# Five PSUM banks for the dense work behind the last score, a split output product, and a reordered prologue

### Which function is being tuned?

```python
# layer 0, x: (4, 256, 256), ctx: (4, 512, 256)
q, k, v = x @ Wq + bq, ctx @ Wk + bk, ctx @ Wv + bv      # heads split off
attn = softmax(q @ k.T * 8 ** -0.5 + mask)
x = layernorm(attn @ v @ Wo + bo + x) * gamma + beta
# layer 1
y = layernorm(x) * ln1_w + ln1_b
q, k, v = y @ q_w + q_b, ctx @ k_w + k_b, ctx @ v_w + v_b
attn = softmax(where(keymask, q @ k.T * 16 ** -0.5, -big))
h = attn @ v @ cproj_w + cproj_b + x
y = layernorm(h) * ln2_w + ln2_b
out = h + gelu(y @ fc_w + fc_b) @ proj_w + proj_b        # 256 -> 1024 -> 256
```

### What does the change do?

From slot 387 on the three score banks join the two misc banks, and a new operation takes the bank of the five that was taken longest ago. Between slots 288 and 416 a small operation (m, o) is placed only where its bank is counted free by its own slot, no longer by the next; p and y hold their bank one slot longer in this count. p0 and p1 of the third batch are placed behind w1 of the last batch, and the last batch's y2 (transposes behind the final norm) comes after three of the eight products of that p1, no longer ahead of them. Each pair of products of p0 waits only for the gelu of its own f, where all of p0 and p1 waited for all four. At the start the load of wq0 moves from ScalarE's queue to SyncE's, the columns of biases are loaded ahead of their copies, and the identity gets a semaphore of its own, so that GpSimd's first work on the columns does not wait for it; 31 warm products become 8, a wait until the first parts are written, and 14. While the first slots run, warm products are also placed in slots that hold nothing but m.

```diff
-COLD, WARM = 9, 31
+COLD, WARM = 9, (8, 14)
+BEFORE_LN = 3
...
-                 "p": lambda: [...] + [((f"p{i}", b), 0) for i in range(int(n[1]))], "c0": lambda: []}
+                 "p": lambda: [...] + [((f"p{i}", b), 0) for i in range(int(n[1]))] + ([(("w1", B - 1), 0)] if b == B - 2 else []), "c0": lambda: []}
...
     def next_bank(busy):
-        if busy is not None:
+        if k >= SLOTS + SR:
+            return next(b for b in recent if busy is None or b != bank_of[busy])
+        if busy is not None and bank_of[busy] < 2:
             return 1 - bank_of[busy]
...
-        bank_free[bank_of[op]] = used[op] + (1 if op[0] in ("f0", "f1", "f2", "f3") else 2) + (... 2 if op[0] in ("o", "c0") else 0)
+        bank_free[bank_of[op]] = used[op] + (1 if op[0] in ("f0", "f1", "f2", "f3") else 2) + (... 2 if op[0] in ("o", "c0") else 1 if op[0][0] in "py" else 0)
...
-        while small and small[0][0] <= k and (over or bank_free[next_bank(now and now[0])] <= k + 1):
+        while small and small[0][0] <= k and (over or bank_free[next_bank(now and now[0])] <= k + (k < L1_SLOT + LB)):
...
+            if op == ("p1", B - 2) and now[1] == BEFORE_LN:
+                large.remove(("y2", B - 1))
+                start(("y2", B - 1), op)
+                row.append(("y2", B - 1, 0))
+                finish(("y2", B - 1), k)
...
-        misc = [ctx.enter_context(nc.psum_tensor(f"misc{i}", [P, LK], F32)) for i in range(2)]
+        misc = [ctx.enter_context(nc.psum_tensor(f"misc{i}", [P, LK], F32)) for i in range(2)] + sc
...
-        W_COUNT = (4, 1, 1, 3, 1, 2, 1, 1)
+        W_COUNT = (3, 1, 1, 3, 1, 2, 1, 1, 1)
...
             load_xT(0)
+            load(7, wq0, Wq0.rearrange("(c p) n -> p c n", p=P))
...
+            last.then_inc(s_const, 1)
             k = COL["fcb"][0]
-            pool.tensor_scalar(fcbh[:], col[:, k:k + FT], 0.5, None, ALU.mult).then_inc(s_const, 1)
+            pool.tensor_scalar(fcbh[:], col[:, k:k + FT], 0.5, None, ALU.mult)
...
-            load(7, wq0, Wq0.rearrange("(c p) n -> p c n", p=P))
+            load(0, col, cols)
             for h in range(HALVES):
                 load(0, colk[h * HALF:(h + 1) * HALF], cols[0:HALF])
-            load(0, col, cols)
-            load(0, ident, eye)
+            load(8, ident, eye)
...
                     t = int(n[1])
-                    if a == 0:
-                        await_(pe, s_g, max((gelus(f, c) for f, c in TANHS if c == b), default=0))
-                        emptied(pe, b, *(f for f in FC if (f, b) not in TANHS))
+                    f = FC[a // 2]
+                    if t == 0 and a % 2 == 0:
+                        if (f, b) in TANHS:
+                            pe.wait_ge(s_g, gelus(f, b))
+                        else:
+                            emptied(pe, b, f)
...
-            for i in range(WARM):
+            for i in range(WARM[0]):
+                warm()
+            written(pe, ("k0", 0), ("q0", 0))
+            for i in range(WARM[1]):
                 warm()
```

More of the change, by code:

```diff
@@ L158, in ready @@
                  "y2": lambda: [(("w1", b), NORM_AT + 2 if b < B - 1 else 1)], "f": lambda: [(("y2", b), 2 if b < B - 1 else 1)] + ([(("p1", b - 1), 0)] if b else []) + [((f"f{i}", b), GELU_AT[1] if i + 2 == int(n[1]) else 0) for i in range(int(n[1]))],
-                 "p": lambda: [(("f3", b), 1 if used[f"f3", b] > BY_TANH else GELU_AT[1] + 2) if ("f3", b) in used else (("f3", b), 0)] + [((f"p{i}", b), 0) for i in range(int(n[1]))], "c0": lambda: []}
+                 "p": lambda: [(("f3", b), 1 if used[f"f3", b] > BY_TANH else GELU_AT[1] + 2) if ("f3", b) in used else (("f3", b), 0)] + [((f"p{i}", b), 0) for i in range(int(n[1]))] + ([(("w1", B - 1), 0)] if b == B - 2 else []), "c0": lambda: []}
         key = n if n in after else n[:2] if n[:2] in after else n[0]
@@ L175, in due @@
         return (ready(n, b) or 0) + (2 if n[0] in "awy" else 16)
-    bank_of, bank_free, last_bank, now = {}, [0, 0], (len(first) - 1) % 2, None
+    bank_of, bank_free, last_bank, now = {}, [0] * (2 + SR), (len(first) - 1) % 2, None
+    recent = list(range(2, 2 + SR)) + [1 - last_bank, last_bank]
     for i, op in enumerate(first):
@@ L188, in start @@
         bank = next_bank(busy)
-        bank_of[op], last_bank = bank, bank
+        bank_of[op] = bank
+        last_bank = bank if bank < 2 else last_bank
+        recent.remove(bank)
+        recent.append(bank)
         order.append(op)
@@ L193, in finish @@
         used[op] = k + 1 + (done == k)
-        bank_free[bank_of[op]] = used[op] + (1 if op[0] in ("f0", "f1", "f2", "f3") else 2) + (FULL_AT + 1 if op[0][:2] in ("k0", "q0", "k1", "q1") else 2 if op[0] in ("o", "c0") else 0)
+        bank_free[bank_of[op]] = used[op] + (1 if op[0] in ("f0", "f1", "f2", "f3") else 2) + (FULL_AT + 1 if op[0][:2] in ("k0", "q0", "k1", "q1") else 2 if op[0] in ("o", "c0") else 1 if op[0][0] in "py" else 0)
     k, cut, done = 0, -SPACING, None
@@ L212, in schedule @@
             if now is None:
-                can = [(due(*op), i, op) for i, op in enumerate(large) if ready(*op) is not None and ready(*op) <= k
+                can = [(due(*op), i, op) for i, op in enumerate(large) if op != ("y2", B - 1) and ready(*op) is not None and ready(*op) <= k
                        and (op[0][:2] not in ("k0", "q0", "k1", "q1") or k >= cut + SPACING)]
@@ L234, in schedule @@
     end = k + 2
-    seq, place = [0, 0], {}
+    seq, place = [0] * (2 + SR), {}
     for op in order:
@@ L475, in build @@
         s_xr = sem("xr_ready")
-        s_mf = [sem(f"misc_full{i}") for i in range(2)]
-        s_me = [sem(f"misc_read{i}") for i in range(2)]
+        s_mf = [sem(f"misc_full{i}") for i in range(2 + SR)]
+        s_me = [sem(f"misc_read{i}") for i in range(2 + SR)]
         s_pt = sem("parts_ready")
@@ L532, in take @@
                 eng.wait_ge(s_me[bank], i)
+            elif bank > 1:
+                eng.wait_ge(s_sr, SLOTS)
             return misc[bank]
@@ L855, in _ @@
             biases()
+            pool.wait_ge(s_w[8], 16 * W_COUNT[8])
             pool.tensor_copy(identb[:], ident[:]).then_inc(s_eye, 1)
@@ L1310, in dense @@
                 elif n == "flag":
-                    pe.wait_ge(s_w[0], 16 * W_COUNT[0])
+                    pe.wait_ge(s_w[8], 16 * W_COUNT[8])
                     pe.wait_ge(s_fl, 1)
@@ L1391, in attention @@
                         dense(n, b, a)
-                    if k < LB and k % GROUP == GROUP - 1 and not PIECES.get(k):
+                    if k < LB and k % GROUP == GROUP - 1 and all(n == "m" for n, _, _ in PIECES.get(k, ())):
                         for _ in range(FILL):
```

### Where does the old version spend its time?

The page is one execution under the profiler, slowest core; times in us unless marked ns, Lnnn a source line. Parts: engine busy times, 40 slices in busy tenths (PEclk is TensorE's granted clock), DMA queues, the critical chain, the costliest instruction groups (busy, mean ns, idle before and its releaser), DMA issues.

```text
span 459.2 us, 7521 instructions
## 1 busy us (share of the span) xinstructions
PE 428.1 (93%) x2701; PEld 195.1 (42%) x2702; DVE 310.6 (68%) x584; ACT 300.3 (65%) x589; POOL 128.5 (28%) x216
## 2 busy tenths in 40 slices
PE   8998999999989999999999999999989999799896
PEld 3444332333223223223233234454555666466685
DVE  5297778777987778788578867787769675531210
ACT  3126777777678876777576776778678558866230
POOL 6333651431443240641234313242201010010100
PEclk9998999999999999799799999999999999999999
DMA  6795594223311135352113327532503000000000
GB/s 192 193 325 170 148 214 154 62 71 59 71 35 28 44 73 127 107 156 92 35 36 104 99 70 200 170 120 105 161 6 107 14 14 2 2 13 13 0 23 27
DMA packets 37675, 41.81 MB, mean 91 GB/s; under 512 B 4384, under 2 KB 32548, under 8 KB 36548
## 3 DMA queue, kind: packets, MB, share of 16 engines
q1 hardware_dynamic: 35276, 39.95, 31.4%
q10 hardware_dynamic: 2360, 1.34, 1.1%
HBM read 25.39 MB, written 15.60 MB: 89 GB/s over the span
## 4 chain that ended last, share of the span: by engine, by line
PE 75%; DVE 9%; ACT 8%; issue 4%; DMA 1%; ACTq 1%; POOL 0%; POOLq 0%; SPq 0%; DVEq 0%
PE sc L1197 14%; PE outp L1249 11%; PE outp L1252 6%; PE st L1217 6%; PE misc L1367 5%; PE st L1223 5%; PE misc L1360 5%; DVE mx L922 5%; ACT pt L1055 4%; PE misc L1280 4%; PE misc L1303 3%; PE misc L1273 3%; PE misc L1267 3%; PE misc L1332 3%; PE misc L1261 2%
## 5 line engine op out<-in xcount | busy, mean ns | idle before, releaser
L922 DVE TENSOR_REDUCE mx<-sc 128x1 f32<-128x512 f32 x384 | 246.1, 684 | 82.1 <-PE sc L1197 81.2
L1055 ACT ACTIVATE pt<-st 128x512 f32<-128x512 f32 x256 | 145.7, 600 | 60.8 <-PE st L1217 59.7
L1055 ACT ACTIVATE pt<-st,kmcol 128x512 f32<-128x512 f32 x128 | 85.4, 690 | 38.7 <-PE st L1223 37.9
L1197 PE MATMUL sc<-stack 48*128 48x512 bf16 (+1 forms) x320 | 106.2, 394 | 4.1 <-DVE mx L922 3.6
L1217 PE MATMUL st<-stack 51*128 51x512 bf16 x256 | 85.7, 395 | 6.0 <-ACT pt L1055 5.2
L1249 PE MATMUL outp<-pt,vs 128*9 128x512 f32 x512 | 69.0, 611 | 0.0
L1197 PEld LDWEIGHTS sc<-stack 48*128 48x128 bf16 (+1 forms) x320 | 22.5, 95 | 75.3 <-DVE mx L922 61.1
L830 POOL CAST mparts<-mx 128x16 bf16<-128x16 f32 x24 | 5.1, 214 | 163.8 <-DVE mx L922 163.5
L1252 PE MATMUL outp<-pt,vs 128*17 128x256 f32 x512 | 34.5, 382 | 0.0
L1360 PE MATMUL misc<-fT,wmlp 128*128 128x256 f32 x128 | 31.6, 381 | 0.9 <-ACT g L1160 0.9
L1217 PEld LDWEIGHTS st<-stack 51*128 51x128 bf16 x256 | 18.6, 93 | 32.3 <-ACT pt L1055 27.7
(11 more groups left out here) (105 smaller groups left out, 460.5 us busy)
## 6 DMA issues: line engine op xcount, KB each, us to landing
kd<-parts SPq DMA_DIRECT2D x48, 128.0 KB
qd<-parts SPq DMA_DIRECT2D x45, 128.0 KB
ks<-kd SPq DMA_DIRECT2D x4, 800.0 KB
stack<-kd SPq DMA_DIRECT2D x4, 800.0 KB
stack<-qd SPq DMA_DIRECT2D x6, 384.0 KB, 6.6
cxT<-in_ctxT SPq DMA_DIRECT2D x4, 512.0 KB, 5.3
qs<-qd SPq DMA_DIRECT2D x4, 400.0 KB
stack<-qd SPq DMA_DIRECT2D x4, 400.0 KB
```

The source lines that it names most:

```text
L922: dve.tensor_reduce(mx[:, n % 2, c:c + 1], sc[k % SR][:], AX.X, ALU.max, negate=True).then_inc(s_sr, 1)
L1055: act.activation(pt[:, s % 3, j, :], stb[k % TR][:], ACT.Exp, bias=bias).then_inc(s_ex, 1)
L1197: ins = pe.matmul(sc[k % SR][:], left, right, start=True, stop=not more)
```

### What were the times without the change?

| | us |
|---|---|
| median of 3 runs (lowest, highest) | 461.2 (457.45, 462.22) |
| the profiled execution's own time | 461.0 |
| its span | 459.2 |
| TensorE matmul busy (PE) | 428.1, 93% of the span |
| VectorE busy (DVE) | 310.6, 68% |
| ScalarE busy (ACT) | 300.3, 65% |
| chain that ended last, share on PE | 75% |

### Faster or slower?

Change in run time: -1.4%.

The changed kernel took 452.94 us (median of 4 runs, 450.82 to 455.77). The kernel before took 459.64 us over the 4 runs that are now to hand (457.45 to 462.22; the 461.2 us above is the median of the first 3). The ratio is 0.9856, with a 95% interval of 0.9807 to 0.9905: by this ratio 6.6 us less, between 4.4 and 8.9 us.

The account below looks back on a forecast made before the run. The prediction took TensorE's order to set the end at both ends of the span: 461.2 - 2.6 (start) - 3.7 (end) - 0.5 (placing of m and o) = 454.4 us, between 450.0 and 459.0.

Parts of the forecast that it names:

- 2.6 us from the start: First scores freed sooner: warm products ending near 20.2 us remove about 1.9 us, earlier key projection and writes 0.7 us.
- 3.7 us from the end: Behind the last slot, TensorE's four standstills removed: 4.2 us at most, 3.7 us counted.
- 0.5 us from the later placing: Between start and end, stricter placing of m and o removes waits for banks or the like: an estimated 0.5 us.
- four holes of 4.2 us: TensorE's standstills behind the last slot: twice 0.93 us for a bank, 1.29 us final norm, 1.02 us last gelu.
- waits that might turn up behind the removed ones: At the end, part of the removed waiting may reappear behind the next wait: 3.7 us counted of 4.2 us.
- writes of the parts that start about 1 us sooner: At the start, first key projection and its writes start about 1 us sooner; 0.7 us counted, as wq0 lands later.
- an earlier start carry through to the end: Following slots are limited by their own maxima and exponentials, so the start's 2.6 us should last to the end.
- the feared reverse: Later m and o delay second-layer shifted scores, about 1 us in each of eight units: about 467 us; slower by over 1%: 0.06.

### Why was the prediction right?

**The main cause is the end.** Behind the last row maximum the kernel before left TensorE standing seven times, 6.5 us in all: for PSUM banks that ScalarE's gelu still read (1.5, 0.9 and 0.9 us), for the final norm (1.3 us), for the last gelu (1.0 us) and twice for exponentials (0.9 us together). The changed kernel waits 1.6 us there, with the same 443 instructions on TensorE, and the stretch from the last row maximum to the end fell from 76.4 to 70.6 us. With the end changed and the old start the kernel took 453.1 us (0.9851 of before); with the new start and the old end 458.4 us (0.9981, and at like granted clock a span about 2 us under that of before). Of the 5.8 us, keeping two banks gave back 3.1 us, and undoing the split product and the waits by pairs of products 2.4 us. The Trainium skill says in "Trainium Kernel Development and Optimization", Best Practices, that consistent bubbles can mean that SBUF or PSUM ran out; the trace agrees for these: the two gaps of 0.93 us are there with two banks and gone with five.

**The time: forecast 454.4 us, measured 452.94 us.** The forecast took 2.6 us from the start, 3.7 us from the end and 0.5 us from the later placing of the small transposes and output transposes. The sum of 6.8 us fits the measured 6.6 us (4.4 to 8.9), but two of its terms were mis-sized in opposite directions, so the close fit is in part luck. The 1.5 us between the two times are about what the starting point explains: the forecast went from 461.2 us, and over the four runs the kernel before took 459.64 us.

**The end was taken too small (3.7 us counted, 5.8 us measured).** The forecast listed four holes of 4.2 us. It passed over the 1.5 us for which the small transposes of the last maxima waited for a bank, which stood behind the slot from which five banks serve (in slot 393), and the 0.9 us for exponentials near it. (In the two kernels with two banks and the later placing the 1.5 us were 0.29 us, with 0.3 and 0.7 us more for exponentials.) The forecast also took 0.5 us off for waits that might turn up behind the removed ones; new ones did, 0.44 and 0.77 us for ScalarE's copies, but the holes that it had passed over more than made up for them.

**The start was taken too large (2.6 us counted, about 1.4 us measured).** This term failed in two places. First, 0.7 us were counted for writes of the parts that start about 1 us sooner. The first was issued at 8.06 instead of 8.82 us and the last 0.4 us sooner, yet the last landed later, and the read-back was issued at 17.24 instead of 17.00 us. In the four traces with the new start it was issued between 16.77 and 17.24 us, in the two with the old start at 17.00 and 17.03 us. (The forecast took 0.6 us for an issue on the queue of the columns from a row that shows 0.80 us for two; the trace has 0.60 us for the columns, with the identity issued right behind them.) In the chain of waits after, the last write takes 3.57 us from 13.60 us on, with the next weights' load issued behind it at 13.95 us (14.92 us before) while the DMA engines' mean share was 0.99 from 14 to 15 us (0.94 before). The Trainium skill says in "DMA: Bandwidth & Descriptors", Issuing engines are not separate DMA queues, that transfers of all issuing engines run on the same 16 DMA engines and interleave; that would let this load delay the write, and no run here moved the load alone to show it. Second, the forecast let an earlier start carry through to the end. The first row maximum came 1.64 us sooner, but the context of the second batch, loaded behind the read-back, came no sooner, and the early scores now ran into it, as a row of TensorE after shows:

```profile
27.56 1.08 PE L1307 MATMUL misc<-cxT,wk 128*64 128x256 f32 x8 [0.51 <-DMA cxT<-in_ctxT]
```

In all six traces this load lands between 27.3 and 27.5 us, whether it is issued at 20.64 or at 21.09 us; the four kernels with the new start wait 0.46 to 0.87 us for it, the two with the old start not at all. So slot 12 was only 1.06 us sooner. What was left held: three kernels with the new start reached slot 48 at 56.6 to 56.8 us and the one with the old start at 58.0 us, none of them with a low granted clock up to there. At the last row maximum the changed kernel with two banks, with the new start, stood at 378.9 us and the one with the old start at 380.3 us, with stretches at low clock of the same length in nearly the same places: 1.4 us (their ends differ as well, but only behind that slot). The medians do not resolve so small a share: with the old start alone put back the ratio was 0.9851, with everything changed 0.9856.

**The later placing was worth about the 0.5 us counted, and the feared reverse did not come.** The forecast's strongest way to a slower kernel was that small transposes placed later would hold up the second layer's shifted scores by 1 us a unit. From slot 240 to slot 344 the row maxima of after run ahead of those of before by a constant 1.2 us, so nothing was held up there; between that slot and slot 383 the schedule places just two small transposes later, in slot 347 instead of 345 and in 379 instead of 378. The first of them also changed its bank. Before, in that place:

```profile
334.42 0.24 PE L1328 MATMUL misc<-identb,mparts 128*48 128x128 bf16 x1 [1.25 <-ACT fT L1107]
```

After, the row has no wait:

```profile
334.21 0.24 PE L1344 MATMUL misc<-identb,mparts 128*48 128x128 bf16 x1
```

From slot 336 to slot 383 the maxima took 57.3 us before and 56.4 us after. With the waits for all gelus put back this took 56.9 us, so 0.4 us belong to the later placing and 0.5 us to the waits by pairs, of which the forecast counted only the one at the end. A further 0.2 us came between slots 128 and 160 in all five traces with the changed schedule, where two small operations are placed a slot later (135 and 139) and a wait of 0.4 us before one of them is gone.

**What stays open.** The traces give 1.4 us for the start, 0.2 and 0.9 us for the slots in between and 5.8 us for the end, together 8.3 us, and the medians 6.6 us. The interval holds both. At like mean granted clock the spans of before and after differ by 8.5 us (459.8 and 451.3 us at 0.985), 6.3 us (median 457.3 and 451.0 us at 0.989) and 7.7 us (mean 456.7 and 449.0 us at 0.992), with one execution of the changed kernel at each. Stretches at a lower granted clock, some of which lie elsewhere in each execution, blur single traces and medians alike by a microsecond or two. That the weight load held up the last write of the parts is not shown.

### What carries over to other kernels?

When one stage of a kernel ends, its PSUM banks are free for what follows; if dense work there waits for an engine that still reads its bank, hand the idle banks over and take the one used longest ago. Read the holes of the busiest engine from the list of its waits for the whole stretch, not from a few large rows, and fill a wait that nothing can shorten (a norm's chain) with a piece of a product that is ready. An earlier start is worth only what the next transfer in the queue lets through: look at when the loads behind it land. And where the granted clock differs between executions, compare executions of like clock before a small share is called nothing.

### What did the runs show of the hardware that was not expected?

TensorE's granted clock fell to half (1.2 of 2.4 GHz) for 3.4 or 6.8 us at a time, two or three times in every trace. One of these stretches begins between 187.1 and 190.0 us in all six traces; a second begins between 217.9 and 220.7 us in four of them and near 270 us in the two others. A third lies early in the traces of before and after, and at 395 us in that of the new start with the old end. Before:

```profile
36.00:40.00 4.00, 3.24 (x13) 1.55 (x13) 3.55 (x7) 3.76 (x6) 2.30 (x3) 0.97 0.67 234
40.00:43.00 3.00, 3.00 (x9) 1.33 (x8) 1.80 (x4) 0.35 (x3) 0.62 (x1) 0.50 0.18 59
```

After:

```profile
36.00:45.00 9.00, 8.09 (x33) 3.67 (x33) 8.15 (x15) 6.84 (x12) 4.51 (x8) 1.00 0.51 160
45.50:48.50 3.00, 3.00 (x14) 0.26 (x12) 1.31 (x3) 1.08 (x2) 2.92 (x3) 0.50 0.69 174
```

TensorE was busy for 81% and 90% of the stretch ahead of it. Its busy share ahead does not settle whether the clock falls: from 391.9 to 395.3 us TensorE was busy for 59% both in the kernel before, whose clock stayed full, and in the one with the new start and the old end, whose clock fell at 395.4 us. The kernel with the old start and the new end had no such stretch near there (clock 1.00 from 36 to 50 us) and reached slot 48 at 58.0 us, the kernel before, with the same start, at 59.0 us: about 1.0 us for the low stretch of the kernel before. Between the first row maximum and slot 48 the lead of after over before went from 1.64 us through 2.75 us to 0.72 us, because before paid its low clock first and after a few slots later. One pair of slots compared across two such traces would have sized the start wrongly in either direction.

What such a stretch costs can be read from the later ones. From slot 208 to slot 248 the row maxima took 34.6 us in the two traces with full clock there, 35.8 us in the one with 3.4 us at half clock, and 37.1 us in the three with 6.8 us: 1.1 and 2.5 us more. Rows of the changed kernel with two banks (full clock) and of the changed kernel (half clock) from there:

```profile
217.00:227.00 10.00, 9.98 (x67) 3.27 (x63) 7.43 (x15) 6.80 (x15) 2.39 (x6) 1.00 0.22 63
```

```profile
219.20:226.00 6.80, 6.80 (x30) 1.81 (x27) 3.56 (x8) 2.84 (x7) 1.45 (x2) 0.50 0.01 2
```
